# Values of the delta memory placed by GpSimd, and the sigmoid's scale in a register

**Profile.** How to read it: one execution, slowest core, us unless ns; L and a number is a source line. 1 busy time by engine, 2 the same in 40 slices (tenths; PEclk the granted TensorE clock), 3 DMA queues, 4 the chain that set the end, 5 groups by cost and what they waited for, 6 DMA issues and landing times. The chain is left out here.

```text
span 4635.0 us, 153297 instructions
## 1 busy us (share of the span) xinstructions
PE 4076.3 (88%) x62327; PEld 2672.8 (58%) x62327; DVE 2212.6 (48%) x10841; ACT 1616.6 (35%) x6146; POOL 1354.2 (29%) x4976
## 2 busy tenths in 40 slices
PE   6579999999999999999999998487784999999994
PEld 3457777777777777777777775332222444444441
DVE  3456555555565555655655553135534222222224
ACT  2323444444444444444444443324441112121210
POOL 0123444445444444454444444301110000000000
PEclk8555555555555555555555555589986899999996
DMA  1000000000000000000000000000000100000000
GB/s 60 2 3 3 3 3 3 3 3 3 3 3 3 3 3 3 3 3 3 3 3 3 3 3 2 1 1 1 1 1 0 37 18 18 18 18 18 18 0 18
DMA packets 30519, 35.33 MB, mean 8 GB/s; under 512 B 12873, under 2 KB 27026, under 8 KB 29842
## 3 DMA queue, kind: packets, MB, share of 16 engines
q1 hardware_dynamic: 29842, 25.89, 1.7%
HBM read 23.79 MB, written 2.10 MB: 6 GB/s over the span
## 5 line engine op out<-in xcount | busy, mean ns | idle before, releaser
L1217 PE MATMUL lstm_z<-h_parts,lstm_Wh_low 128*128 128x2 f16 x16384 | 748.6, 167 | 228.9 <-DVE h_parts L1499 207.4
L1217 PEld LDWEIGHTS lstm_z<-h_parts,lstm_Wh_low 128*128 128x128 f16 x16384 | 656.6, 108 | 470.5 <-DVE h_parts L1499 434.6
L1425 ACT ACTIVATE cell_and_gates<-z_gfi,unscale 128x12 f32<-128x12 f32 x1024 | 311.4, 304 | 1256.8 <-DVE z_gfi L1479 1256.8
L1223 PE MATMUL lstm_z<-h_parts,lstm_Wh_high 128*128 128x4 f16 x16384 | 690.1, 166 | 1.4 <-DVE h_parts L1502 0.6
L1223 PEld LDWEIGHTS lstm_z<-h_parts,lstm_Wh_high 128*128 128x128 f16 x16384 | 595.4, 104 | 3.0 <-DVE h_parts L1502 1.9
L1613 POOL TENSOR_SCALAR cell_and_gates<-half_cell 128x4 f32<-128x4 f32 x1024 | 230.4, 225 | 1227.2 <-DVE half_cell L1492 1223.0
L1064 PE MATMUL up_psum<-rT,expert_w 128*128 x1024 | 476.7, 598 | 0.0
L1071 PE MATMUL down_psum<-gelu_weighted,expert_w 128*128 128x512 f32 x1024 | 470.8, 592 | 0.0
L1479 DVE TENSOR_REDUCE z_gfi<-lstm_z 128x12 f32<-128x24 f32 x1024 | 183.0, 179 | 551.8 <-PE lstm_z L1223 549.2
L1119 DVE TENSOR_TENSOR gelu_weighted<-gelu,weight_in_rows 128x512 f32<-128x512 f32 x256 | 176.7, 692 | 561.3 <-ACT gelu L1096 561.3
L1096 ACT ACTIVATE gelu<-up_psum,expert_b 128x512 f32<-128x512 f32 x256 | 175.1, 687 | 674.2 <-PE up_psum L1064 674.1
(11 more groups left out here) (296 smaller groups left out, 6730.4 us busy)
## 6 DMA issues: line engine op xcount, KB each, us to landing
expert_w<-in_L_ffn_w_dram SPq DMA_DIRECT2D x16, 1024.0 KB, 7.3
x_rows<-in_x_dram SPq DMA_DIRECT2D x2, 1024.0 KB, 6.7
out_dram<-out_rows SPq DMA_DIRECT2D x2, 1024.0 KB, 4.4
lstm_Wh<-in_L_cond_Wh_dram SPq DMA_DIRECT2D x1, 1024.0 KB, 9.8
lstm_Wx<-in_L_cond_Wx_dram SPq DMA_DIRECT2D x1, 1024.0 KB, 10.4
w_qkv<-in_L_ffn_w_qkv_dram SPq DMA_DIRECT2D x1, 768.0 KB
rnn_Wh<-in_L_cond_Wh_dram SPq DMA_DIRECT2D x1, 256.0 KB, 8.6
six_projections<-in_L_attn_Wk_dram SPq DMA_DIRECT2D x1, 256.0 KB
```

What stands on the lines that cost most here:

```text
L1217: pe.matmul(bank[:, 4 * n:4 * n + B], low[:, k, at_w:at_w + 128], parts(k)[:, 0], start=False, stop=False, skip_group_check=True)
L1223: mm = pe.matmul(bank[:, 4 * n:4 * n + 2 * B], high[:, k, at_w:at_w + 128], parts(k), start=False, stop=True, skip_group_check=True)
L1425: act.activation(c.gates[n % 2][:, 4:16], c.z[:], ACT.Sigmoid, scale=c.unscale[:, 0:1]).then_inc(c.s_sig, 1)
```

**Timings so far.**

| what | value |
|---|---|
| median of three runs | 4626.44 us |
| profiled execution, its own time | 4636.69 us |
| its span in the trace | 4635.0 us |
| PE busy | 4076.3 us (88%) |
| DVE busy | 2212.6 us (48%) |
| ACT busy | 1616.6 us (35%) |
| GpSimd (POOL) busy | 1354.2 us (29%) |
| PE granted clock, 1500 to 2000 us | 0.50 |
| L1431 ACT tanh of the cell, constant scale, x1024 | mean 205 ns |
| L1425 ACT sigmoid of the gates, scale from a tile, x1024 | mean 304 ns |
| L1627 GpSimd decayed state, 128x128, in 1500 to 2000 us | mean 399 ns |
| L1511 DVE own group's rows, 128x128, in 1500 to 2000 us | mean 284 ns |

**Reference program.**

```
# LSTM
z = xz_t + prev_h @ Wh
ai, af, ao, ag = jnp.split(z, 4, axis=1)
next_c = sigmoid(af) * prev_c + sigmoid(ai) * tanh(ag)
next_h = sigmoid(ao) * jnp.tanh(next_c)
# delta memory: two steps a token, the first without values (v, k_t, q_t are zero in it)
bS = jnp.einsum('bhk,bhkv->bhv', b_t, S)
S = jnp.exp(g)[..., None] * S + a_t[..., None] * bS[:, :, None, :] + k_t[..., None] * v_t[:, :, None, :]
o = jnp.einsum('bhk,bhkv->bhv', q_t, S)
# RNN
next_h = jnp.tanh(xw_t + prev_h @ Wh)
```

**Patch.** PE no longer places the values. DVE turns the value columns of a chunk into rows by one transpose (at `o` 14); GpSimd writes each pair's values into the rows of `U` by a product with a mask, in an odd slot three slots ahead of the pair's reads; DVE then copies the reads over it from the bank where a second mask says so. The part of the output that came through the value columns is added by GpSimd at the mixing step. ACT's sigmoids of the LSTM and the tanh of the RNN take their scale from a register that is loaded once, and DVE waits for one ACT semaphore less ahead of the hidden state.

```diff
@@ PE, read_state
-                    pe.wait_ge(*made("v_columns", ci))
                     pe.wait_ge(*made("read_vectors", ci))
                 at = p % (2 * PAIRS)
-                if p < NP:
-                    for h in range(4):
-                        rows = slice(32 * h, 32 * h + 32)
-                        pe.matmul(c.delta_bank[rows, 0:128], c.V[ci % 2][rows, i].rearrange("p g j -> p (g j)"),
-                                  c.tile_ident[rows].rearrange("p g v -> p (g v)"), start=True, stop=False,
-                                  skip_group_check=True)
                 for h in range(4):
                     rows = slice(32 * h, 32 * h + 32)
                     mm = pe.matmul(c.delta_bank[rows, 0:128], c.R[rows, at].rearrange("p g j -> p (g j)"),
-                                   c.S[p % 2][rows].rearrange("p g v -> p (g v)"), start=(p == NP), stop=True,
+                                   c.S[p % 2][rows].rearrange("p g v -> p (g v)"), start=True, stop=True,
                                    skip_group_check=True)
@@ ACT
+            of_lstm, of_rnn = act.alloc_register("unscale_lstm"), act.alloc_register("unscale_rnn")
+            act.reg_load(of_lstm, c.unscale[0:1, 0:1].bitcast(i32))
+            act.reg_load(of_rnn, c.unscale[0:1, 1:2].bitcast(i32))
...
-                act.activation(c.gates[n % 2][:, 4:16], c.z[:], ACT.Sigmoid, scale=c.unscale[:, 0:1]).then_inc(c.s_sig, 1)
+                act.activation(c.gates[n % 2][:, 4:16], c.z[:], ACT.Sigmoid, scale=of_lstm).then_inc(c.s_sig, 1)
                 act.wait_ge(c.s_zo, n + 1)
-                act.activation(c.so[:], c.zo[:], ACT.Sigmoid, scale=c.unscale[:, 0:1]).then_inc(c.s_so, 1)
+                act.activation(c.so[:], c.zo[:], ACT.Sigmoid, scale=of_lstm).then_inc(c.s_so, 1)
...
-                act.activation(r, c.rz[:], ACT.Tanh, scale=c.unscale[:, 1:2]).then_inc(c.s_rh, 1)
+                act.activation(r, c.rz[:], ACT.Tanh, scale=of_rnn).then_inc(c.s_rh, 1)
@@ DVE
             def hidden(n):
-                v.wait_ge(c.s_so, n + 1)
                 v.wait_ge(c.s_tc, n + 1)
...
             def own_groups(p):
                 v.wait_ge(c.s_U, p + 1)
-                v.tensor_tensor(c.U[:, p % (2 * PAIRS)], c.delta_bank[:, 0:128],
-                                c.block_mask[:].rearrange("p g v -> p (g v)"), ALU.mult).then_inc(c.s_ub, 1)
+                if p < NP:
+                    v.wait_ge(c.s_pre, p + 1)
+                v.copy_predicated(c.U[:, p % (2 * PAIRS)], c.own_reads[:].rearrange("p g v -> p (g v)").bitcast(i32),
+                                  c.delta_bank[:, 0:128]).then_inc(c.s_ub, 1)
...
+                if o == 14:
+                    v.wait_ge(*made("minus_silu_v", ci))
+                    if ci >= 2:
+                        v.wait_ge(c.s_pre, PAIRS * (ci - 1))
+                    v.transpose(c.VT[ci % 2][:].rearrange("p n v -> p (n v)"), c.V[:].rearrange("p n g j -> p (n g j)"))\
                      .then_inc(c.s_prep["dve"], 1)
@@ GpSimd
+            def place_values(p):
+                ci, i = p // PAIRS, p % PAIRS
+                if i == 0:
+                    pool.wait_ge(*made("v_rows", ci))
+                    if ci >= 2:
+                        pool.wait_ge(c.m_o, ci - 1)
+                pool.tensor_tensor(c.U[:, p % (2 * PAIRS)].rearrange("p (g v) -> p g v", g=4),
+                                   c.VT[ci % 2][:, i:i + 1].to_broadcast([128, 4, RD]), c.own_values[:], ALU.mult)\
+                    .then_inc(c.s_pre, 1)
...
                     pool.wait_ge(c.m_o, done)
-                    for j, row in enumerate((5, 2)):
-                        last = pool.tensor_tensor(
-                            c.t_y[:, 64 * j:64 * j + 64].rearrange("p (n g) -> p n g", g=4), diagonal_of(row, j),
-                            sg[:, 64 * j:64 * j + 64].rearrange("p (n g) -> p n g", g=4), ALU.mult)
-                    last.then_inc(c.m_y, 1)
+                    pool.wait_ge(*made("o_part", ci))
+                    pool.tensor_tensor(c.t_od[:].rearrange("p (n g) -> p n g", g=4), diagonal_of(5, 0),
+                                       c.t_ox[ci % 3][:].rearrange("p (n g) -> p n g", g=4), ALU.add).then_inc(c.m_od, 1)
+                    pool.tensor_tensor(c.t_y[:, 64:128].rearrange("p (n g) -> p n g", g=4), diagonal_of(2, 1),
+                                       sg[:, 64:128].rearrange("p (n g) -> p n g", g=4), ALU.mult)
+                    pool.wait_ge(c.m_od, done)
+                    pool.tensor_tensor(c.t_y[:, 0:64], c.t_od[:], sg[:, 0:64], ALU.mult).then_inc(c.m_y, 1)
...
+                n = s - DELTA_LAG + 3
+                if 0 <= n < 2 * NP and n % 2 == 0:
+                    place_values(n // 2)
```

More of the change, by code:

```diff
@@ L338 @@
     "act": ("sig_k", "decay", "sig_beta", "sig_q", "k_norm", "sig_v", "sig_gate"),
-    "dve": ("silu_k", "silu_q", "k_unit", "minus_silu_v", "gamma_part", "dots_times_ky", "write_parts", "v_columns", "write_rows"),
+    "dve": ("silu_k", "silu_q", "k_unit", "minus_silu_v", "v_rows", "gamma_part", "dots_times_ky", "write_parts", "o_part", "write_rows"),
     "pool": ("k_squared", "decay_of_pair", "k_norm_inverse", "k_norm_of_head", "fk", "kfk", "bk", "bbk", "bfk", "write_k", "half_y", "y", "outer", "decayed_vectors", "q_shifted", "read_part", "read_vectors", "write_part", "write_vectors"),
@@ L349, in _ @@
         def _(v):
-            v.tensor_reduce(c.diag[:], c.ident[:].rearrange("p (h v) -> p v h", v=32), AX.X, ALU.add).then_inc(c.s_set, 1)
+            v.tensor_reduce(c.diag[:], c.ident[:].rearrange("p (h v) -> p v h", v=32), AX.X, ALU.add)
             v.memset(c.hab[:, :, 0, 2 * CH - 1], 0.0)
@@ L355, in _ @@
             v.memset(c.gates[0][:, 0:4], 0.5)
-            v.wait_ge(c.s_set, 1)
-            v.tensor_copy(c.tile_ident[:], c.diag[:].rearrange("p (o v) -> p o v", o=1).to_broadcast([128, 4, RD]))
         @block.gpsimd
@@ L362, in _ @@
             pool.memset(c.W[:], 0.0)
-            for i in range(2):
-                pool.memset(c.V[i][:], 0.0)
-            pool.memset(c.block_mask[:], 1.0).then_inc(c.s_set2, 1)
-            for h in range(4):
[L367 to L373, removed]
+            pool.memset(c.V[:], 0.0)
+            pool.memset(c.own_values[:], 1.0)
+            pool.memset(c.own_reads[:], 1.0).then_inc(c.s_set2, 1)
+            steps = 1
+            for mask, first, last in ((c.own_reads, 0, 5), (c.own_values, 6, 7)):
+                for h in range(4):
+                    m = mask[32 * h:32 * h + 32]
+                    for base, sign in ((-first, 1), (last, -1)):
+                        pool.wait_ge(c.s_set2, steps)
+                        pool.affine_select(out=m, in_=m, compare_op=ALU.is_ge, fill=0.0, base=base,
+                                           pattern=[[-8 * sign, 4], [0, RD]], channel_multiplier=sign).then_inc(c.s_set2, 1)
+                        steps += 1
 def phases_recurrent(c):
@@ L389, in phases_recurrent @@
         c.R = c.sb("read_vectors", [128, 2 * PAIRS, 4, 8], f32, st)
-        c.V = [c.sb(f"v_columns{i}", [128, PAIRS, 4, 8], f32, st) for i in range(2)]
+        c.V = c.sb("v_columns", [128, PAIRS, 4, 8], f32, st)
+        c.VT = [c.sb(f"v_rows_of_chunk{i}", [128, PAIRS, RD], f32, st) for i in range(2)]
+        c.t_ox = [c.sb(f"chunk_o_part{i}", [128, 64], f32, st) for i in range(3)]
+        c.t_od = c.sb("chunk_o", [128, 64], f32, st)
         c.W = c.sb("write_vectors", [128, PAIRS, 4, 8], f32, st)
@@ L414, in phases_recurrent @@
         c.mix_bank = c.pb("mix_products", st)
-        c.s_set, c.s_set2, c.s_half = c.sem("diagonal_made"), c.sem("group_mask_step"), c.sem("exponent_set")
+        c.s_set2, c.s_half = c.sem("group_mask_step"), c.sem("exponent_set")
+        c.s_pre, c.m_od = c.sem("delta_values_placed"), c.sem("mix_o_summed")
         (c.s_gif, c.s_o, c.s_z, c.s_zo, c.s_sig, c.s_so, c.s_t8, c.s_c, c.s_cs, c.s_tc, c.s_ha, c.s_h, c.s_hb) = (
@@ L1316, in prepare @@
                     if ci:
-                        pe.wait_ge(*made("v_columns", ci - 1))
+                        pe.wait_ge(*made("o_part", ci - 1))
                     project(ci, 0, 0, pa, 0, None)
@@ L1539, in prepare @@
                     v.wait_ge(*made("sig_v", ci))
-                    dst = c.V[ci % 2][:].rearrange("p n g j -> p j (n g)")[:, 6:8, :]
+                    dst = c.V[:].rearrange("p n g j -> p j (n g)")[:, 6:8, :]
                     v.scalar_tensor_tensor(dst, pb[:, 256:384].rearrange("p (j n) -> p j n", j=2), c.unscale6[:, 1, 4:5],
                                            c.t_sv[:].rearrange("p (j n) -> p j n", j=2), ALU.mult, ALU.mult)\
+                     .then_inc(c.s_prep["dve"], 1)
+                if o == 14:
[3 more added lines that the diff above has]
+                    v.transpose(c.VT[ci % 2][:].rearrange("p n v -> p (n v)"), c.V[:].rearrange("p n g j -> p (n g j)"))\
                      .then_inc(c.s_prep["dve"], 1)
@@ L1555, in prepare @@
```

(10 more changed lines are left out.)

**Effect.** New time over old: 0.9648, so faster.

The changed kernel takes 4467.39 us (median of four runs, 4464.56 to 4468.6), the kernel before 4628.3 us beside it: a ratio of 0.9648, 95% interval 0.9631 to 0.9665, 161 us less. The two profiled executions lie 168.6 us apart (spans of 4635.0 and 4466.4 us). From the first to the last tanh of the LSTM's cell, 1024 of them, the trace has 2668.75 us before and 2512.24 us after, so 156.5 us of the 168.6 lie in the slots with an LSTM step. Another 11.2 us lie in the 124 RNN steps that are left behind the last LSTM step: they took 197.6 us before and 186.4 us after, from one tanh of the RNN to the next.

What follows compares the result with a forecast made beforehand. It took the LSTM chain to set ordinary slots at 2.32 us, and PE those where its gap work is longer. 86 us (PE) + 35 us (ACT) - 10 us (GpSimd) = 111 us less: 4515 us, range 4440 to 4575.

Steps and rivals of the forecast that it cites:

- PE's relief: Recurrent stage, even slots: PE no longer spends 0.43 us placing the values; 86 us less over 32 chunks.
- The ACT term: Sigmoid in the LSTM chain: half of the 0.09 us between tile and constant scale, in some 750 slots; 35 us less.
- 750 that the chain sets: LSTM slots whose time the closed chain across PE, DVE and ACT sets: some 750, each gaining half of 0.09 us.
- 2.7 us a chunk: Even slots of one chunk: five lose 1.0 us together, four 1.7 us; about 2.7 us with a little lost between.
- the slot with the RNN's products: One of four even slots in a chunk said to be able to give the full 0.43 us of placing.
- ordinary even slots: Even slots of 2.32 us, set by the closed chain: they get nothing from PE's relief.
- GpSimd's and DVE's part: Added GpSimd products of about 0.40 us in odd slots, a DVE transpose per chunk, a predicated copy; 10 us allowed.
- The way to the other side: Copy takes twice 0.28 us, late GpSimd placements delay recurrent products in eight slots a chunk; over 200 us, about 4680; slower 0.05.
- the prediction's own gains of 121 us: Recurrent stage: the two gains, 86 us from PE's relief and 35 us from the sigmoid's scale, before 10 us off for GpSimd.

**Why the prediction's range held, and where its terms were off.**

The prediction was 111 us less, 4515 us, with a range of 4440 to 4575 us; measured were 161 us less, 4467.39 us. The range holds the time, but the shares were the other way round. Of its sum, 86 us were for relieving PE of the placing, 35 us for the shorter chain, and 10 us were taken off for GpSimd. Measured, the chain alone (the values still on PE) brought 104 us, and the placing alone (scales and waits as before) 31 us. PE's relief was put too high and GpSimd's cost too low, the chain far too low; that these errors partly cancel, in a range 135 us wide, is luck.

**The main cause is the shorter chain.** The step from one LSTM state to the next sets the slot wherever PE does not, and it went from 2.32 to 2.16 us. With the register scales and the missing wait alone, and the values still on PE, the kernel took 104 us less (4527.82 us against 4631.87); with the placing alone it took 31 us less (4600.55 us). The remaining 26 us are paid only when both are done, since an even slot with a projection was held at 2.48 us by PE and would have been held at 2.32 us by the chain.

**The ACT term was mis-sized.** The prediction saw that the sigmoid with a scale from a tile took 0.30 us and a tanh with a constant scale 0.205 us, but counted half of the 0.09 us, because the reader of the tanh began later behind its end (0.11 us) than the reader of the sigmoid (0.04 us). It took that, in effect, as a sign that the shorter instruction would not be read as much earlier. That step failed. The sigmoid's reader came 0.10 us earlier, the whole difference. The late start behind the tanh was a cost of its own: DVE's second wait, which the change removes too and which the prediction gave nothing. With two waits there, the one that is written last, for the tanh, stands as a separate instruction of 21 ns, and the hidden state started 0.066 us behind it. With this wait put back alone the kernel took 4524.13 us, 57 us more, and the hidden state started 0.31 instead of 0.24 us behind the tanh's start. With the scales from the tile as well it took 4600.55 us, so the scales are worth another 76 us. Of these, about 9 us lie outside the LSTM slots: with the RNN's scale alone from the tile, the 124 RNN steps behind the last LSTM step took 195.3 instead of 186.4 us, which the prediction did not count. The number of slots was off the other way: it counted 750 that the chain sets; on top of the placing, 582 of 1023 got shorter by 0.13 to 0.20 us, about the full 0.16 us of the chain, and others by a part. So the term of 35 us measured 104 us alone, and some 130 us on top of the placing.

**PE's relief was sized about right in a full chunk, and less well slot by slot.** The prediction counted 2.7 us a chunk; with the placing alone the slots that got shorter lost 2.5 us together. Over the whole trace they lost 69 us and not 86; for one thing, the prediction multiplied by 32 chunks, while the delta memory starts 66 slots late and those slots gained nothing. Its single slots were further off: the slot with the RNN's products lost 0.64 us, more than the 0.43 us that PE was spared, while the slot ahead of it grew by 0.22 us, and an odd slot that it had not named lost 0.29 us. It foresaw that ordinary even slots gain nothing, and the ordinary slots stayed at 2.32 us with the placing alone.

**GpSimd's and DVE's part was under-sized.** The prediction allowed 10 us. With the placing alone the slots that got longer grew by 1.3 us a chunk, 34 us over the trace. The GpSimd product took 456 ns, not the 399 ns of the decay that it was priced by, but the size comes from two other things. First, not every odd slot has idle GpSimd time: in slots 9 and 10 of a chunk of the changed kernel GpSimd is busy 99% and 94% of the time, and PE waits for its squares; moving one of a chunk's 16 placements from slot 9 to slot 7 took 0.41 us out of slots 9 to 11 and brought the kernel to 4457.06 us. Second, where GpSimd multiplies, DVE's small operations in the chain can take longer. Slot 23 of the changed kernel:

```profile
1505.95 0.59 POOL L1727 TENSOR_TENSOR read_vectors<-chunk_read_part,chunk_dots_times_ky 128x192 f32<-128x192 f32 x1
1505.98 0.58 DVE L1492 TENSOR_TENSOR half_cell<-cell_parts 128x4 f32<-128x4 f32 x1
...
1506.59 0.21 ACT L1431 ACTIVATE tanh_cell<-half_cell 128x4 f32<-128x4 f32 x1 [0.66 <-DVE half_cell L1492]
```

The sum of the cell, 0.16 us in the median, lasts until GpSimd's product ends; the slot takes 2.56 us instead of the chain's 2.16. Over all 1024 the longest was 249 ns before and 577 ns after. Before the change the same product held up the operation ahead of the sum instead, which then took 0.29 us, and the slot took 2.45 us; the placement pushed the product back onto the sum. The kernel with the RNN's scale alone from the tile is the counter-case, with the same placement and the same product:

```profile
1346.27 0.16 DVE L1491 TENSOR_TENSOR half_cell<-cell_parts 128x4 f32<-128x4 f32 x1
1346.29 0.60 POOL L1726 TENSOR_TENSOR read_vectors<-chunk_read_part,chunk_dots_times_ky 128x192 f32<-128x192 f32 x1
```

Here the product starts 0.02 us behind the sum and not 0.03 us ahead of it: the sum takes 0.16 us, and slot 23 takes 2.19 us. The same shows in all the chain's DVE operations that read two inputs from SBUF (the cell's parts, its sum, the hidden state; 3072 in a trace): 151 took over 0.20 us before, 265 with the placing alone, 193 in the changed kernel. Every one of them began while a GpSimd instruction ran, and all but 3 of them, in the changed kernel, ended within 0.05 us behind the end of one. Not every overlap holds one up: 1171 others in the changed kernel began beside a GpSimd instruction and took 0.20 us or less. DVE's reductions of the PE products, whose input is in PSUM, never took over 0.185 us. The Trainium skill, page "GPSIMD Engine Reference", section "1. Specifications", says that GpSimd shares its SBUF interfaces with DVE and contends with DVE instructions that have two inputs in SBUF; the trace agrees, and adds the size. How the 34 us divide between the two causes is not shown.

**The way to the other side did not come.** It had the predicated copy take twice the product's 0.28 us; it took 300 ns against 284 ns. GpSimd's lateness did cost, but 34 us and not over 200. Its time was also added up wrongly: with the prediction's own gains of 121 us, a cost of over 200 us gives over 4705 us and not 4680.

**What to carry to other kernels.**

In a closed chain across engines, measure the distance from one start to the reader's start at each hop and compare the hops: a hop that is longer than its like by 0.07 us is a cost with a cause, not noise to be set against another gain. Where an instruction waits for two semaphores, drop the one that the other implies (here worth 57 us of 4524), or write the one that comes last first (50 us). Ask of a link with slack whether it has slack in every stage: the RNN's tanh had some beside the LSTM and none behind it. When work moves from a full engine to an idle one, look at the slots where the idle one is full, and at what small operations on the chain its long ones can hold up; moving a single placement per chunk brought a further 10 us by the medians, at the edge of the noise.

**What the runs showed of the hardware that was not expected.**

- A second wait of DVE that had long been met cost 0.07 us in each of 1024 steps when it was written ahead of the wait that comes last, and nothing when it was written behind it (4524.13 against 4473.78 us). In both traces the wait that is written last is a separate instruction of DVE's sequencer, 21 ns long; where it was the one met last, the operation started 0.066 us behind it.
- A scale held in a register costs ACT as little as a constant: 204 ns for the 128x4 sigmoid (283 ns from a tile), 205 ns for the tanh with a constant. The RNN's tanh took 192 ns (285 ns from a tile), and a step of the RNN alone 1.36 us instead of 1.45.
- A DVE sum of 128x4 with both inputs in SBUF lasted 0.58 us instead of 0.16 us when a 0.59 us product of GpSimd had started 0.03 us ahead of it, and 0.16 us when the product started 0.02 us behind it.
